# Causal attention and a quantized MLP on eight cores: softmax row sums added over tiles by VectorE and GpSimd before TensorE sums over partitions

## The chip, the cores and the metric

The kernel runs on the eight cores of one Trainium2 chip. Each core takes two of the sixteen sequences and shares nothing with the others. The time is that of the slowest core, in microseconds (us).

## The reference

```python
q, k, v = (split_heads(x @ W) for W in (Wq, Wk, Wv))     # 16 heads of 64, s = 2048, D = 1024
scores = 0.125 * einsum('bqhd,bkhd->bhqk', q, k) - 50.0 * causal
attn = softmax(scores)
out = einsum('bhqk,bkhd->bqhd', attn, v).reshape(b, s, 1024) @ Wr
x = layernorm(x + out)
gate, up = silu(bitlinear(x, w_gate)), bitlinear(x, w_up)  # inner 4096
x = layernorm(x + bitlinear(gate * up, w_down))
# bitlinear: activations rounded to 127 steps of their row's maximum,
#            weights rounded to -1, 0, 1 times their mean absolute value
```

## The kernel before

A core works through 16 pairs of heads (8 for each sequence). For each pair the queries are cut into 4 tiles of 512 (qt) and the keys into chunks of 128 (kc); two chunks make a group, 20 groups a pair, 320 in all. In each group TensorE makes transposed scores (keys on partitions, both heads side by side, [128, 1024] in PSUM), ScalarE writes their exponentials to one of four fp32 tiles `pf`, VectorE writes the bf16 low part `plo`, and TensorE multiplies values by high and low parts one group later. Every fp32 operand is a bf16 high part and a bf16 low part, so a product is three matmuls. The softmax row sums are matmuls of a column of ones with each high and low part, two heads by two parts in four column strips of one PSUM bank, `r_bank`. Projections of the next pair are filled in between, and in groups 20 to 299 the three MLP weights are read twice, once for their mean and once to be quantized (96 slots of each kind, one 128x1024 piece per group). When a query tile ends, its sums go through DRAM to be inverted and come back broadcast, and GpSimd normalises the outputs. After the attention come the output projection, the MLP and both norms, for 32 blocks of 128 rows.

Of the kernel before, what the change touches and what calls it, by code (L numbers as in the profile page):

```python
# [18 lines left out]
G_ALL = NP * NG  # L19
TAIL = 12  # L20
# [49 lines left out]
X_IN = {-1: [(0, 0, 0), (0, 0, 1)], 0: [(0, 1, 0), (0, 1, 1)], 1: [(0, 2, 0), (0, 2, 1)], 3: [(0, 3, 0), (0, 3, 1)]}  # L70
X_IN.update({NG * 7 - 4 + 5 * c + hf: [(1, c, hf)] for c in range(4) for hf in (0, 1)})
# [46 lines left out]
def build(known):  # L118
# [11 lines left out]
    mask_in = dram("mask", [128, 256], F32, "ExternalInput")  # L130
# [18 lines left out]
    mask = fixed("mask_sb", [128, 256], F32)  # L149
# [21 lines left out]
    with ExitStack() as esa:  # L171
# [6 lines left out]
        xst = [pa(f"xst{i}", [128, 4 * 512], F32) for i in (0, 1)]  # L178
# [17 lines left out]
        rcp = [pa(f"rcp{i}", [128, 512], F32) for i in range(2)]  # L196
# [3 lines left out]
        onf = pa("onf", [128, 512], F32)  # L200
    with ExitStack() as esb:
        def pb(name, shape, dtype, **kw):
            return esb.enter_context(nc.sbuf_tensor(name, shape, dtype, **kw)).ap()
        wrh = pb("wrh", [128, DC * D], BF16)
        wrl = pb("wrl", [128, DC * D], BF16)
        wg = pb("wg", [128, DC * INNER], FP8)
        wu = pb("wu", [128, DC * INNER], FP8)
        zb = [pb(f"zb{i}", [128, D], F32) for i in range(5)]
        obh = [pb(f"obh{i}", [128, D], BF16) for i in range(2)]
        obl = [pb(f"obl{i}", [128, D], BF16) for i in range(2)]  # L210
        xqt = [pb(f"xqt{i}", [128, D], BF16, is_transpose_dest=True) for i in range(4)]
        xq = pb("xq", [128, D], BF16)
        xu = pb("xu", [128, D], F32)
        wd = pb("wd", [128, OC * D], FP8)
        h = pb("h", [128, INNER], F32)
        hq = pb("hq", [128, INNER], BF16)
        sg = [pb(f"sg{i}", [128, 512], F32) for i in range(2)]
        hqt = [pb(f"hqt{i}", [128, INNER], BF16, is_transpose_dest=True) for i in range(2)]
# [16 lines left out]

    rhl = pq.bitcast(BF16)


    def sync_prog(e):
        def load_x(s, c, hf):  # L240
            if (s, c) != (0, 0):
                ps, pc = (s, c - 1) if c else (0, 3)
                e.wait_ge(C["xl"], C.at("xl", (ps, pc, hf)))
            e.dma_start(out=xst[hf].rearrange("p (dh t) -> p dh t", dh=4),
                        in_=xt_in[s].rearrange("(dh p) t -> p dh t", p=128)[:, 4 * hf:4 * hf + 4,
                                                                           c * 512:(c + 1) * 512]
                        ).then_inc(C[f"xld{hf}"], C.up(f"xld{hf}", (s, c), 16))
# [21 lines left out]
        def norm(g):  # L269
            if g - 3 in ENDS:  # L270
                n, qt = ENDS[g - 3]
                e.wait_ge(C["rc"], C.at("rc", (n, qt)))
                e.dma_start(out=r_sc[qt], in_=rcp[qt % 2][0:128:32, :]).then_inc(
                    C[f"r1{qt}"], C.up(f"r1{qt}", n, 16))
            if g - 4 in ENDS:
                n, qt = ENDS[g - 4]
# [4 lines left out]
            if g - 6 in ENDS:  # L281
                n, qt = ENDS[g - 6]
# [4 lines left out]
            if g - 7 in ENDS:  # L287
                n, qt = ENDS[g - 7]
# [7 lines left out]
            if g - 11 in ENDS:  # L296
                n, qt = ENDS[g - 11]
# [6 lines left out]
        def prep(k):  # L304
# [24 lines left out]
            if prep_step(k - 4, "abs") and PREP[k - 4][2] == 31:  # L329
# [3 lines left out]
                    C["tl"], C.up("tl", m, 16))  # L333
# [39 lines left out]
        load_w(0, "k", None)  # L373
        load_w(0, "q", None)
        for g in range(-1, G_ALL + TAIL):
# [3 lines left out]
            for s, c, hf in X_IN.get(g + 1, ()) if g + 1 > -1 else ():  # L379
                load_x(s, c, hf)  # L380
# [28 lines left out]
            if g == G_ALL:  # L409
                e.wait_ge(C["av"], C.at("av", G_ALL - 1))  # L410
                e.dma_start(out=wd, in_=wf_sc[2]).then_inc(C["wdl"], C.up("wdl", 0, 16))
# [27 lines left out]
    def tensor_prog(e):  # L439
        def half_unit(u, hf):  # L440
# [7 lines left out]
            if n % 8 == 0:  # L448
                e.wait_ge(C["xl"], C.at("xl", (n // 8, c, hf)))
            for dh in range(4 * hf, 4 * hf + 4):  # L450
                ws = slice(dh * 128, dh * 128 + 128)
# [27 lines left out]
        def values(g):  # L479
            n, qt, kc0 = tile_of(g, 0)  # L480
            par = n % 2
            if kc0 == 0:
                e.wait_ge(C[f"vt{qt % 2}"], C.at(f"vt{qt % 2}", (n, qt)))
                if g > 1:
                    pn, pt = ENDS[g - 1]
                    e.wait_ge(C["oc"], C.at("oc", (pn, pt)))
                    e.wait_ge(C["rc"], C.at("rc", (pn, pt)))
            for i in (0, 1):
# [4 lines left out]
                for vt, hi in ((vh, True), (vl, True), (vh, False)):  # L493
                    for hd in (0, 1):
                        e.matmul(o_bank[64 * hd:64 * hd + 64, a:512],  # L495
# [31 lines left out]
        def gate_up(b):  # L527
# [4 lines left out]
            for ot in range(OT):  # L532
# [12 lines left out]
                i.then_inc(C["gu"], C.up("gu", (b, ot)))  # L545

# [28 lines left out]
        for b in range(NB + 1):  # L575
# [3 lines left out]
            if b < NB:  # L579
# [5 lines left out]
    def scalar_prog(e):  # L585
# [14 lines left out]
        def x_high(s, c, hf):  # L600
            e.wait_ge(C[f"xld{hf}"], C.at(f"xld{hf}", (s, c)))
            if s:
                e.wait_ge(C["pj"], C.at("pj", (7, "q", c)))
            e.activation(xh[c][:, 2048 * hf:2048 * hf + 2048], xst[hf], AF.Copy).then_inc(  # L604
                C["xh"], C.up("xh", (s, c, hf)))
# [10 lines left out]
        def exps(g, i):  # L616
# [68 lines left out]
        def slot(g):  # L685
            for u in DONE_IN.get(g - 1, ()):
                unit_high(u)
            if g - 2 in ENDS:
                row_copy(*ENDS[g - 2])
# [5 lines left out]
            for s, c, hf in X_IN.get(g, ()):  # L695
                x_high(s, c, hf)
# [9 lines left out]
        for b in range(NB + 1):  # L706
            for ot in range(OT if b < NB else 0):
# [5 lines left out]
                elif ot == 0:  # L713
                    e.wait_ge(C["on"], C.at("on", (15, 1)))
# [15 lines left out]
    def vector_prog(e):  # L730
# [9 lines left out]
        def x_low(s, c, hf):  # L740
            e.wait_ge(C["xh"], C.at("xh", (s, c, hf)))
            e.tensor_tensor(xl[c][:, 2048 * hf:2048 * hf + 2048], xst[hf], xh[c][:, 2048 * hf:2048 * hf + 2048],
                            ALU.subtract).then_inc(C["xl"], C.up("xl", (s, c, hf)))

        def masked(g, i):
            n, qt, kc = tile_of(g, i)
            if kc >= 4 * qt:
# [3 lines left out]
                e.tensor_tensor(v, v, mask.rearrange("p (h c) -> p h c", h=2), ALU.add).then_inc(  # L751
# [9 lines left out]

        def out_copy(n, qt):
            e.wait_ge(C["av"], C.at("av", NG * n + LAST_OF[qt]))
            if n:
                e.wait_ge(C["on"], C.at("on", (n - 1, qt)))
# [12 lines left out]
        def prep(k):  # L778
# [4 lines left out]
            if prep_step(k - 6, "abs") and PREP[k - 6][2] == 31:  # L783
                m = PREP[k - 6][1]
                mc, sc = mcol[:, m:m + 1], scol[:, m:m + 1]
                e.wait_ge(C["tl"], C.at("tl", m))
# [125 lines left out]
        def slot(g):  # L912
            for u in DONE_IN.get(g - 1, ()):
                unit_low(u)
            if g - 2 in ENDS:
                out_copy(*ENDS[g - 2])
            if 0 <= g < G_ALL:
# [4 lines left out]
            if g - 5 in ENDS:  # L922
                row_inv(*ENDS[g - 5])
            for s, c, hf in X_IN.get(g, ()):
                x_low(s, c, hf)
# [11 lines left out]
        for b in range(NB + 1):  # L937
            for ot in range(OT if b < NB else 0):
# [32 lines left out]
    def pool_prog(e):  # L971
# [7 lines left out]
        def out_norm(n, qt):  # L979
# [22 lines left out]

        for g in range(-1, G_ALL + TAIL):
            for m, w in W_IN.get(g, ()):
# [3 lines left out]
            if g - 9 in ENDS:  # L1008
                out_norm(*ENDS[g - 9])
# [33 lines left out]
```

## Time and profile before

| | before |
|---|---|
| median of three runs | 3748.4 us |
| lowest and highest run | 3716.47 and 3755.49 us |
| the profiled execution | 3721.21 us, its span 3719.7 us |
| TensorE busy | 3625.6 us (97%) |
| VectorE busy | 1965.4 us (53%) |
| ScalarE busy | 1504.7 us (40%) |
| GpSimd busy | 570.0 us (15%) |
| mean granted TensorE clock, eight cores | 0.994 to 0.998 |

An engine's busy time is the sum of its instructions. In the profile's names PE is TensorE, DVE is VectorE, ACT is ScalarE and POOL is GpSimd. The attention takes roughly the first 2075 us of the span; GpSimd works only there.

### The profile page before, as it was taken

The numbers are of one execution on the slowest core, as the hardware profiler recorded it, in microseconds if no ns is written. First come the engines' busy times: TensorE is split into PE (matmuls) and PEld (weight loads), VectorE is DVE, ScalarE is ACT, GpSimd is POOL, SyncE is SP. The second block draws the span as 40 slices with busy tenths as digits, with TensorE's granted clock in tenths as the row PEclk, the third lists the DMA queues.
The fourth block names the chain that finished last, engine by engine and source line by source line (L and its number), as shares of the span: only waits on it lengthen the run. The fifth ranks groups of instructions, "written<-read, shape, count | busy, mean of one in ns | idle before, by whom it ended". The sixth has DMA issues, their size and how long they took to land.

```text
span 3719.7 us, 61352 instructions; the slowest of 8 cores (3698.1 to 3719.7 us)
## 1 busy us (share of the span) xinstructions
PE 3625.6 (97%) x22243; PEld 1560.6 (42%) x22528; DVE 1965.4 (53%) x2984; ACT 1504.7 (40%) x1806; POOL 570.0 (15%) x340
## 2 busy tenths in 40 slices
PE   7999999999999999999999899999999999999998
PEld 3444434443334444444443344444444444444443
DVE  4454577545766455765555534444444444444444
ACT  3355455555555555554333322232222322222222
POOL 0111065202444223531121000000000000000000
PEclk9999999999999999999999999999999999999999
DMA  4155465444654544533116312212332122221321
GB/s 124 36 129 126 67 146 139 125 118 98 178 139 126 131 83 113 156 103 98 43 50 197 89 40 63 63 36 59 63 63 59 37 61 63 63 54 41 63 51 43
DMA packets 455016, 328.63 MB, mean 88 GB/s; under 512 B 366272, under 2 KB 395456, under 8 KB 454080
## 3 DMA queue, kind: packets, MB, share of 16 engines
q1 hardware_dynamic: 454720, 324.69, 36.2%
q8 instruction: 185, 3.03, 0.4%
q14 instruction: 111, 0.91, 0.1%
HBM read 214.76 MB, written 51.12 MB: 71 GB/s over the span
## 4 chain that ended last, share of the span: by engine, by line
PE 93%; issue 2%; DVE 2%; DMA 1%; ACT 1%; SPq 0%; another core or an unknown queue 0%; DVEq 0%; ACTq 0%
PE bank L454 25%; PE sbank L542 12%; PE sbank L543 12%; PE bank L558 12%; PE bank L495 10%; PE sbank L475 10%; PE bank L523 9%; PE bank L504 3%; PE bank L506 1%; DMA xst<-xt 1%; DVE plo L759 1%; ACT pf L627 1%; DMA r_sc<-rcp 0%; ACT xh L604 0%; SPq L265 0%
## 5 line engine op out<-in xcount | busy, mean ns | idle before, releaser
L759 DVE TENSOR_TENSOR plo<-pf 128x1024 bf16<-128x1024 f32 (+3 forms) x640 | 757.6, 1224 | 484.1 <-ACT pf L627 483.9
L627 ACT ACTIVATE pf<-sbank,negC 128x1024 f32<-128x1024 f32 (+3 forms) x640 | 596.4, 983 | 658.2 <-DVE sbank L751 355.6
L542 PE MATMUL sbank<-wg,xqt 128*128 128x512 fp8e4 x2048 | 779.0, 380 | 13.7 <-DVE h L945 9.1
L543 PE MATMUL sbank<-wu,xqt 128*128 128x512 fp8e4 x2048 | 779.0, 380 | 0.0
L945 DVE TENSOR_TENSOR h<-sbank,sg 128x512 f32<-128x512 f32 x256 | 177.0, 691 | 692.4 <-ACT sg L715 692.3
L558 PE MATMUL bank<-wd,hqt 128*128 128x512 fp8e4 x2048 | 447.2, 379 | 1.1 <-DVE zb L859 1.1
L715 ACT ACTIVATE sg<-sbank,cg 128x512 f32<-128x512 f32 x256 | 175.7, 687 | 584.5 <-PE sbank L543 584.1
L542 PEld LDWEIGHTS sbank<-wg,xqt 128*128 128x128 bf16 x2048 | 200.9, 98 | 260.0 <-issue 20.4
L543 PEld LDWEIGHTS sbank<-wu,xqt 128*128 128x128 bf16 x2048 | 201.0, 98 | 241.9 <-issue 3.2
L558 PEld LDWEIGHTS bank<-wd,hqt 128*128 128x128 bf16 x2048 | 200.2, 98 | 243.1 <-issue 1.6
L495 PE MATMUL bank<-pf,vh 128*64 128x512 bf16 (+3 forms) x1280 | 237.3, 367 | 9.7 <-DVE ocp L766 9.7
L999 POOL TENSOR_TENSOR pq<-pw,magic 128x1024 fp8e4<-128x1024 f32 x96 | 201.0, 2101 | 216.2 <-DVE pw L797 216.2
L475 PE MATMUL sbank<-qh,kh 64*128 64x512 bf16 (+3 forms) x1280 | 226.1, 350 | 7.1 <-ACT pf L627 5.2
L495 PE MATMUL bank<-pf,vl 128*64 128x512 bf16 (+3 forms) x1280 | 229.6, 355 | 0.0
L475 PE MATMUL sbank<-ql,kh 64*128 64x512 bf16 (+3 forms) x1280 | 222.8, 344 | 0.0
L495 PE MATMUL bank<-plo,vh 128*64 128x512 bf16 (+3 forms) x1280 | 220.9, 347 | 0.0
L475 PE MATMUL sbank<-qh,kl 64*128 64x512 bf16 (+3 forms) x1280 | 219.7, 344 | 0.0
L454 PE MATMUL bank<-xl,whk 128*128 128x512 bf16 x512 | 195.1, 381 | 13.1 <-issue 10.0
L454 PE MATMUL bank<-xl,whq 128*128 128x512 bf16 x511 | 193.7, 379 | 12.5 <-issue 12.1
L985 POOL TENSOR_TENSOR onf<-ocp,rb 128x512 f32<-128x512 f32 x64 | 104.9, 1639 | 623.5 <-DMA rb<-ri_sc 623.5
L454 PE MATMUL bank<-xl,whv 128*128 128x512 bf16 x512 | 196.0, 383 | 3.6 <-issue 0.5
L523 PE MATMUL bank<-wrl,obh 128*128 128x512 bf16 x512 | 194.0, 379 | 5.0 <-DVE zb L811 2.6
(111 smaller groups left out, 5019.5 us busy)
## 6 DMA issues: line engine op xcount, KB each, us to landing
pw<-wf SPq DMA_DIRECT2D x192, 512.0 KB, 5.6
wst<-wp SPq DMA_DIRECT2D x45, 512.0 KB, 5.7
xst<-xt SPq DMA_DIRECT2D x16, 1024.0 KB, 7.3
rb<-ri_sc SPq DMA_DIRECT2D x128, 128.0 KB, 4.9
zb<-x SPq DMA_DIRECT2D x32, 512.0 KB, 5.8
y<-zb SPq DMA_DIRECT2D x32, 512.0 KB, 6.1
wf_sc<-pq SPq DMA_DIRECT2D x96, 128.0 KB, 5.2
oth_sc<-onh SPq DMA_DIRECT2D x64, 128.0 KB, 3.0
```

The costliest lines, as they stand in the source:

```text
L454: i = e.matmul(bank[4 + k % 2], wt[w][:, ws], xt[c][:, xs], start=dh == 0 and wt is wh and xt is xh, stop=dh == 7 and wt is wl)
L475: m = e.matmul(s_bank[i][:, 512 * hd + a:512 * hd + 512], kt[par][r, ks], qv[par][r, qs], start=kt is kh and qv is qh, stop=kt is kl)
L495: e.matmul(o_bank[64 * hd:64 * hd + 64, a:512], vt[par][:, kc * 128 + 64 * hd:kc * 128 + 64 * hd + 64], high_view(ip, hd, a) if hi else pl ...
L523: i = e.matmul(bank[4 + jt], ot[r][:, ps], wt[:, cs], start=pr == 0 and wt is wrh and ot is obh, stop=pr == DC - 1 and ot is obl)
L542: e.matmul(bank[bg], xqt[b % 4][:, dh * 128:dh * 128 + 128], wg[:, ws], start=dh == 0, stop=dh == 7)
L543: i = e.matmul(bank[bg + 1], xqt[b % 4][:, dh * 128:dh * 128 + 128], wu[:, ws], start=dh == 0, stop=dh == 7)
L558: i = e.matmul(bank[6 + jt], hqt[b % 2][:, oc * 128:oc * 128 + 128], wd[:, oc * D + jt * 512:oc * D + jt * 512 + 512], start=oc == 0, stop ...
L627: e.activation(two(pf[ip], a), two(s_bank[i], a), AF.Exp, bias=negC, scale=0.125).then_inc(C["ex"], C.up("ex", (g, i)))
L715: e.activation(sg[ot % 2], bank[2 * (ot % 2)], AF.Silu, scale=cg[:, b:b + 1]).then_inc(C["sg"], C.up("sg", (b, ot)))
L759: e.tensor_tensor(two(plo[ip], a), two(pf[ip], a), hv, ALU.subtract).then_inc(C["lo"], C.up("lo", (g, i)))
L945: e.tensor_tensor(hs, bank[2 * (ot % 2) + 1], sg[ot % 2], ALU.mult).then_inc(C["hm"], C.up("hm", (b, ot)))
L999: e.tensor_tensor(pq[:, i % 4 * 1024:i % 4 * 1024 + 1024], pw[(k - 2) % 5], magic.broadcast_to([128, 1024]), ALU.subtract, saturate=False) ...
```

## The change

The row-sum matmuls in each group are gone. VectorE adds the first exponential tile of each group to `acc_v` and GpSimd adds the second to `acc_g`, both in fp32; at the end of a query tile GpSimd adds the two into `tot`, VectorE writes the low part `totl`, and TensorE sums `tot`'s high part and `totl` over partitions with four matmuls, three groups later. An exponential of ScalarE now waits, before it writes its `pf` buffer again, for the sum of two groups earlier as well. The chain that inverts the sums starts two groups later. The normalised output is written over its input, which with smaller x staging (quarters in place of halves, in two buffers) and one buffer `rcp` makes room for the new tiles. The mask is stored once and broadcast over the two heads. At the end of the attention the last row sums stand inside the first block of the MLP.

```diff
-X_IN = {-1: [(0, 0, 0), (0, 0, 1)], 0: [(0, 1, 0), (0, 1, 1)], 1: [(0, 2, 0), (0, 2, 1)], 3: [(0, 3, 0), (0, 3, 1)]}
-X_IN.update({NG * 7 - 4 + 5 * c + hf: [(1, c, hf)] for c in range(4) for hf in (0, 1)})
+X_IN = {g: [(0, c, p) for p in range(4)] for g, c in ((-1, 0), (0, 1), (1, 2), (3, 3))}
+X_IN.update({NG * 7 - 5 + 5 * c + p: [(1, c, p)] for c in range(4) for p in range(4)})
...
-        xst = [pa(f"xst{i}", [128, 4 * 512], F32) for i in (0, 1)]
+        xst = [pa(f"xst{i}", [128, 2 * 512], F32) for i in (0, 1)]
...
-        rcp = [pa(f"rcp{i}", [128, 512], F32) for i in range(2)]
+        rcp = pa("rcp", [128, 512], F32)
...
-        onf = pa("onf", [128, 512], F32)
+        acc_v = pa("acc_v", [128, 1024], F32)
+        acc_g = pa("acc_g", [128, 1024], F32)
+        tot = pa("tot", [128, 1024], F32)
+        totl = pa("totl", [128, 1024], BF16)
...
@@ tensor_prog, values @@
                 first, last = kc == 0, kc == 4 * qt + 3
                 for vt, hi in ((vh, True), (vl, True), (vh, False)):
                     for hd in (0, 1):
-                        e.matmul(o_bank[64 * hd:64 * hd + 64, a:512],
+                        m = e.matmul(o_bank[64 * hd:64 * hd + 64, a:512],
                                  vt[par][:, kc * 128 + 64 * hd:kc * 128 + 64 * hd + 64],
                                  high_view(ip, hd, a) if hi else plo[ip][:, 512 * hd + a:512 * hd + 512],
                                  start=first and vt is vh and hi, stop=last and not hi)
-            for i in (0, 1):
-                kc = kc0 + i
-                a, ip = qk_cols(qt, kc), (2 * g + i) % 4
-                first, last = kc == 0, kc == 4 * qt + 3
-                for hd in (0, 1):
-                    e.matmul(r_bank[64 * hd:64 * hd + 32, a:512], ones_bf, high_view(ip, hd, a),
-                             start=first, stop=last)
-                    m = e.matmul(r_bank[64 * hd + 32:64 * hd + 64, a:512], ones_bf,
-                                 plo[ip][:, 512 * hd + a:512 * hd + 512], start=first, stop=last)
             m.then_inc(C["av"], C.up("av", g))
+
+        def row_sums(n, qt):
+            e.wait_ge(C["tl"], C.at("tl", (n, qt)))
+            if n or qt:
+                pn, pt = (n, qt - 1) if qt else (n - 1, 3)
+                e.wait_ge(C["rc"], C.at("rc", (pn, pt)))
+            for hd in (0, 1):
+                e.matmul(r_bank[64 * hd:64 * hd + 32, :], ones_bf, tot_high(hd), start=True, stop=True)
+                m = e.matmul(r_bank[64 * hd + 32:64 * hd + 64, :], ones_bf, totl[:, 512 * hd:512 * hd + 512],
+                             start=True, stop=True)
+            m.then_inc(C["rw"], C.up("rw", (n, qt)))
 
...
         for g in range(G_ALL + 1):
+            if g - 3 in ENDS:
+                row_sums(*ENDS[g - 3])
             if g < G_ALL:
                 scores(g)
...
@@ scalar_prog, exps and row_copy @@
             if g >= 2:
                 e.wait_ge(C["av"], C.at("av", g - 2))
+                if i == 0:
+                    e.wait_ge(C["sv"], C.at("sv", g - 2))
+                else:
+                    e.wait_ge(C["sp"], C.at("sp", g - 2))
             elif (g, i) in ((0, 0), (0, 1), (1, 0)):
                 e.wait_ge(C["wl"], C.at("wl", (0, "q")))
             e.activation(two(pf[ip], a), two(s_bank[i], a), AF.Exp, bias=negC, scale=0.125).then_inc(
                 C["ex"], C.up("ex", (g, i)))
 
         def row_copy(n, qt):
-            e.wait_ge(C["av"], C.at("av", NG * n + LAST_OF[qt]))
-            if n or qt >= 2:
-                pn, pt = (n, qt - 2) if qt >= 2 else (n - 1, qt + 2)
+            e.wait_ge(C["rw"], C.at("rw", (n, qt)))
+            if n or qt:
+                pn, pt = (n, qt - 1) if qt else (n - 1, 3)
                 e.wait_ge(C[f"r1{pt}"], C.at(f"r1{pt}", pn))
-            e.activation(rcp[qt % 2], r_bank, AF.Copy).then_inc(C["rc"], C.up("rc", (n, qt)))
+            e.activation(rcp, r_bank, AF.Copy).then_inc(C["rc"], C.up("rc", (n, qt)))
...
@@ vector_prog @@
+        def sum_tile(g):
+            n, qt, kc = tile_of(g, 0)
+            a, ip = qk_cols(qt, kc), 2 * g % 4
+            if kc == 0:
+                if g:
+                    e.wait_ge(C["tt"], C.at("tt", ENDS[g - 1]))
+                e.tensor_copy(acc_v, pf[ip]).then_inc(C["sv"], C.up("sv", g))
+            else:
+                e.wait_ge(C["sv"], C.at("sv", g - 1))
+                e.tensor_tensor(two(acc_v, a), two(acc_v, a), two(pf[ip], a), ALU.add).then_inc(
+                    C["sv"], C.up("sv", g))
+
+        def tot_low(n, qt):
+            hv = tot.bitcast(BF16).rearrange("p (h c two) -> p h c two", h=2, two=2)[:, :, :, 1]
+            e.wait_ge(C["tt"], C.at("tt", (n, qt)))
+            if n or qt:
+                pn, pt = (n, qt - 1) if qt else (n - 1, 3)
+                e.wait_ge(C["rw"], C.at("rw", (pn, pt)))
+            e.tensor_tensor(two(totl, 0), two(tot, 0), hv, ALU.subtract).then_inc(C["tl"], C.up("tl", (n, qt)))
+
...
             if g - 2 in ENDS:
                 out_copy(*ENDS[g - 2])
+                tot_low(*ENDS[g - 2])
             if 0 <= g < G_ALL:
                 masked(g, 0)
                 masked(g, 1)
                 low(g, 0)
                 low(g, 1)
-            if g - 5 in ENDS:
-                row_inv(*ENDS[g - 5])
-            for s, c, hf in X_IN.get(g, ()):
-                x_low(s, c, hf)
+                sum_tile(g)
+            if g - 7 in ENDS:
+                row_inv(*ENDS[g - 7])
+            for s, c, p in X_IN.get(g, ()):
+                x_low(s, c, p)
...
@@ gpsimd_prog @@
             e.wait_ge(C["oc"], C.at("oc", (n, qt)))
-            if (n, qt) != (0, 0):
-                e.wait_ge(C["ol"], C.at("ol", (n, qt - 1) if qt else (n - 1, 3)))
-            e.tensor_tensor(onf, ocp[qt], rb[par], ALU.mult).then_inc(C["on"], C.up("on", (n, qt)))
+            o = ocp[qt]
+            e.tensor_tensor(o, o, rb[par], ALU.mult).then_inc(C["on"], C.up("on", (n, qt)))
             e.wait_ge(C["on"], C.at("on", (n, qt)))
             if n or qt >= 2:
                 e.wait_ge(C[f"so{par}"], C.at(f"so{par}", (n, qt - 2) if qt >= 2 else (n - 1, qt + 2)))
-            e.tensor_copy(onh[par], onf).then_inc(C["oh"], C.up("oh", (n, qt)))
+            e.tensor_copy(onh[par], o).then_inc(C["oh"], C.up("oh", (n, qt)))
             e.wait_ge(C["oh"], C.at("oh", (n, qt)))
-            e.tensor_tensor(onl[par], onf, onh[par], ALU.subtract).then_inc(C["ol"], C.up("ol", (n, qt)))
+            e.tensor_tensor(onl[par], o, onh[par], ALU.subtract).then_inc(C["ol"], C.up("ol", (n, qt)))
+
+        def sum_tile(g):
+            n, qt, kc = tile_of(g, 1)
+            a, ip = qk_cols(qt, kc), (2 * g + 1) % 4
+            e.wait_ge(C["ex"], C.at("ex", (g, 1)))
+            if kc == 1:
+                if g:
+                    e.wait_ge(C["tt"], C.at("tt", ENDS[g - 1]))
+                if a:
+                    e.memset(acc_g.rearrange("p (h c) -> p h c", h=2)[:, :, 0:a], 0.0).then_inc(
+                        C["sz"], C.up("sz", g))
+                e.tensor_copy(two(acc_g, a), two(pf[ip], a)).then_inc(C["sp"], C.up("sp", g))
+            else:
+                e.wait_ge(C["sp"], C.at("sp", g - 1))
+                if kc == 3 and qt == 0:
+                    e.wait_ge(C["sz"], C.at("sz", g - 1))
+                e.tensor_tensor(two(acc_g, a), two(acc_g, a), two(pf[ip], a), ALU.add).then_inc(
+                    C["sp"], C.up("sp", g))
+
+        def sum_all(n, qt):
+            g = NG * n + LAST_OF[qt]
+            e.wait_ge(C["sp"], C.at("sp", g))
+            e.wait_ge(C["sv"], C.at("sv", g))
+            if n or qt:
+                pn, pt = (n, qt - 1) if qt else (n - 1, 3)
+                e.wait_ge(C["rw"], C.at("rw", (pn, pt)))
+            e.tensor_tensor(tot, acc_v, acc_g, ALU.add).then_inc(C["tt"], C.up("tt", (n, qt)))
 
         def prep(k):
             if prep_step(k - 2, "q"):
@@ -1001,12 +1075,16 @@
                     C["pp"], C.up("pp", (m, i)))
 
         for g in range(-1, G_ALL + TAIL):
+            if 0 <= g < G_ALL:
+                sum_tile(g)
+            if g in ENDS:
+                sum_all(*ENDS[g])
             for m, w in W_IN.get(g, ()):
                 w_low(m, w)
             if g in PREP_NO:
                 prep(PREP_NO[g])
-            if g - 9 in ENDS:
-                out_norm(*ENDS[g - 9])
+            if g - 11 in ENDS:
+                out_norm(*ENDS[g - 11])
```

## Rows read from the trace of the kernel before

**Rows 1.** The chain that ended last, its shares of the span by line (page, part 4).

```profile
PE bank L454 25%; PE sbank L542 12%; PE sbank L543 12%; PE bank L558 12%; PE bank L495 10%; PE sbank L475 10%; PE bank L523 9%; PE bank L504 3%; PE bank L506 1%; DMA xst<-xt 1%; DVE plo L759 1%; ACT pf L627 1%; DMA r_sc<-rcp 0%; ACT xh L604 0%; SPq L265 0%
```

**Rows 2.** Single lines: minimum/median/maximum duration in ns, first and last start in us.

```profile
L759 DVE TENSOR_TENSOR plo<-pf x640: 409/1218/3157, 36.9 to 2070.6; 128x1024 bf16<-128x1024 f32 x160
...
L797 DVE TENSOR_SCALAR pw<-pw x96: 676/685/2639, 460.8 to 1619.7; 128x1024 f32<-128x1024 f32 x96
...
L985 POOL TENSOR_TENSOR onf<-ocp,rb x64: 1258/1292/2342, 121.6 to 2104.5; 128x512 f32<-128x512 f32 x64
...
L999 POOL TENSOR_TENSOR pq<-pw,magic x96: 1887/1895/2972, 469.8 to 1622.3; 128x1024 fp8e4<-128x1024 f32 x96
```

**Rows 3.** Timeline, 1100 to 1120 us, of VectorE and GpSimd: start, duration (us).

```profile
1100.85 2.09 DVE L759 TENSOR_TENSOR plo<-pf 128x1024 bf16<-128x1024 f32 x2 [0.88 <-ACT pf L627]
...
1112.24 4.73 POOL L999 TENSOR_TENSOR pq<-pw,magic 128x1024 fp8e4<-128x1024 f32 x2
...
1113.97 4.08 DVE L759 TENSOR_TENSOR plo<-pf 128x1024 bf16<-128x1024 f32 x2 [3.68 <-ACT pf L627]
```

More of the change, by code:

```diff
@@ L19 @@
 G_ALL = NP * NG
-TAIL = 12
+TAIL = 15
 GROUPS = [(qt, j) for qt in range(4) for j in range(2 * qt + 2)]
@@ L129, in build @@
     wf_in = dram("wf", [3, 128, 32 * 1024], F32, "ExternalInput")
-    mask_in = dram("mask", [128, 256], F32, "ExternalInput")
+    mask_in = dram("mask", [128, 128], F32, "ExternalInput")
     y_out = dram("y", [SEQS * S, D], F32, "ExternalOutput")
@@ L147, in fixed @@
         return nc.alloc_sbuf_tensor(name, shape, dtype).ap()
-    mask = fixed("mask_sb", [128, 256], F32)
+    mask = fixed("mask_sb", [128, 128], F32)
     ones_bf = fixed("ones_bf", [128, 32], BF16)
@@ L213, in build @@
         xu = pb("xu", [128, D], F32)
+        sg = [pb(f"sg{i}", [128, 512], F32) for i in range(2)]
         wd = pb("wd", [128, OC * D], FP8)
@@ L216, in build @@
         hq = pb("hq", [128, INNER], BF16)
-        sg = [pb(f"sg{i}", [128, 512], F32) for i in range(2)]
         hqt = [pb(f"hqt{i}", [128, INNER], BF16, is_transpose_dest=True) for i in range(2)]
@@ L234, in high_view, with tot_high, load_x @@
         return pf[i].bitcast(BF16).rearrange("p (h c two) -> p h c two", h=2, two=2)[:, hd, a:512, 1]
+    def tot_high(hd):
+        return tot.bitcast(BF16).rearrange("p (h c two) -> p h c two", h=2, two=2)[:, hd, :, 1]
     rhl = pq.bitcast(BF16)
     def sync_prog(e):
[L240 to L245, printed above, removed]
+        def load_x(s, c, p):
+            if (s, c, p) > (0, 0, 1):
+                before = (s, c, p - 2) if p >= 2 else (s, c - 1, p + 2) if c else (0, 3, p + 2)
+                e.wait_ge(C["xl"], C.at("xl", before))
+            e.dma_start(out=xst[p % 2].rearrange("p (dh t) -> p dh t", dh=2),
+                        in_=xt_in[s].rearrange("(dh p) t -> p dh t", p=128)[:, 2 * p:2 * p + 2,
                                                                            c * 512:(c + 1) * 512]
-                        ).then_inc(C[f"xld{hf}"], C.up(f"xld{hf}", (s, c), 16))
+                        ).then_inc(C[f"xld{p % 2}"], C.up(f"xld{p % 2}", (s, c, p), 16))
         def load_w(m, w, prev):
@@ L269, in norm @@
         def norm(g):
-            if g - 3 in ENDS:
-                n, qt = ENDS[g - 3]
+            if g - 5 in ENDS:
+                n, qt = ENDS[g - 5]
                 e.wait_ge(C["rc"], C.at("rc", (n, qt)))
-                e.dma_start(out=r_sc[qt], in_=rcp[qt % 2][0:128:32, :]).then_inc(
+                e.dma_start(out=r_sc[qt], in_=rcp[0:128:32, :]).then_inc(
                     C[f"r1{qt}"], C.up(f"r1{qt}", n, 16))
-            if g - 4 in ENDS:
-                n, qt = ENDS[g - 4]
+            if g - 6 in ENDS:
+                n, qt = ENDS[g - 6]
                 e.wait_ge(C[f"r1{qt}"], C.at(f"r1{qt}", n))
@@ L280, in norm @@
                     C[f"r2{qt}"], C.up(f"r2{qt}", n, 16))
-            if g - 6 in ENDS:
-                n, qt = ENDS[g - 6]
+            if g - 8 in ENDS:
+                n, qt = ENDS[g - 8]
                 e.wait_ge(C["rr"], C.at("rr", (n, qt)))
@@ L286, in norm @@
                     C[f"r3{qt}"], C.up(f"r3{qt}", n, 16))
-            if g - 7 in ENDS:
-                n, qt = ENDS[g - 7]
+            if g - 9 in ENDS:
+                n, qt = ENDS[g - 9]
                 e.wait_ge(C[f"r3{qt}"], C.at(f"r3{qt}", n))
@@ L295, in norm @@
                         C[f"r4{qt % 2}"], C.up(f"r4{qt % 2}", (n, qt), 16))
-            if g - 11 in ENDS:
-                n, qt = ENDS[g - 11]
+            if g - 13 in ENDS:
+                n, qt = ENDS[g - 13]
                 e.wait_ge(C["ol"], C.at("ol", (n, qt)))
@@ L332, in prep @@
                 e.dma_start(out=mrow, in_=tot_sc[m:m + 1, :].broadcast_to([128, 128])).then_inc(
-                    C["tl"], C.up("tl", m, 16))
+                    C["ml"], C.up("ml", m, 16))
             if prep_step(k - 3, "q"):
@@ L373, in sync_prog @@
         load_w(0, "k", None)
+        load_x(0, 0, 2)
+        load_x(0, 0, 3)
         load_w(0, "q", None)
@@ L378, in sync_prog @@
                     transpose_v(u[0], u[2])
-            for s, c, hf in X_IN.get(g + 1, ()) if g + 1 > -1 else ():
-                load_x(s, c, hf)
+            for s, c, p in X_IN.get(g + 1, ()):
+                load_x(s, c, p)
             if g + 1 in W_IN and g >= 0:
@@ L410, in sync_prog @@
                 e.wait_ge(C["av"], C.at("av", G_ALL - 1))
+                e.wait_ge(C["tt"], C.at("tt", (15, 3)))
                 e.dma_start(out=wd, in_=wf_sc[2]).then_inc(C["wdl"], C.up("wdl", 0, 16))
@@ L447, in half_unit @@
                     e.wait_ge(C["wl"], C.at("wl", (n, w)))
-            if n % 8 == 0:
-                e.wait_ge(C["xl"], C.at("xl", (n // 8, c, hf)))
             for dh in range(4 * hf, 4 * hf + 4):
+                if n % 8 == 0 and dh % 2 == 0:
+                    e.wait_ge(C["xl"], C.at("xl", (n // 8, c, dh // 2)))
                 ws = slice(dh * 128, dh * 128 + 128)
@@ L484, in values @@
                 if g > 1:
-                    pn, pt = ENDS[g - 1]
-                    e.wait_ge(C["oc"], C.at("oc", (pn, pt)))
-                    e.wait_ge(C["rc"], C.at("rc", (pn, pt)))
+                    e.wait_ge(C["oc"], C.at("oc", ENDS[g - 1]))
             for i in (0, 1):
@@ L525, in out_proj, with gate_up @@
             i.then_inc(C["wr"], C.up("wr", (b, jt)))
-        def gate_up(b):
+        def gate_up(b, last_rows=False):
             e.wait_ge(C["xt"], C.at("xt", b))
@@ L545, in gate_up @@
                 i.then_inc(C["gu"], C.up("gu", (b, ot)))
+                if last_rows and ot == 1:
+                    row_sums(15, 3)
         def down(b):
@@ L578, in tensor_prog @@
                 out_proj(b + 1, 1)
-            if b < NB:
+            if b == 0:
+                gate_up(0, True)
+            elif b < NB:
                 gate_up(b)
@@ L598, in unit_high, with x_high @@
             e.activation(dst, b, AF.Copy).then_inc(C["ph"], C.up("ph", u))
-        def x_high(s, c, hf):
-            e.wait_ge(C[f"xld{hf}"], C.at(f"xld{hf}", (s, c)))
+        def x_high(s, c, p):
+            e.wait_ge(C[f"xld{p % 2}"], C.at(f"xld{p % 2}", (s, c, p)))
             if s:
                 e.wait_ge(C["pj"], C.at("pj", (7, "q", c)))
-            e.activation(xh[c][:, 2048 * hf:2048 * hf + 2048], xst[hf], AF.Copy).then_inc(
-                C["xh"], C.up("xh", (s, c, hf)))
+            e.activation(xh[c][:, 1024 * p:1024 * p + 1024], xst[p % 2], AF.Copy).then_inc(
+                C["xh"], C.up("xh", (s, c, p)))
         def w_high(m, w):
@@ L671, in scale_x @@
             e.wait_ge(C["sx"], C.at("sx", b))
+            if b == 0:
+                e.wait_ge(C["vt0"], C.at("vt0", (15, 2)))
+                e.wait_ge(C["vt1"], C.at("vt1", (15, 3)))
             if b:
@@ L687, in slot @@
                 unit_high(u)
-            if g - 2 in ENDS:
-                row_copy(*ENDS[g - 2])
+            if g - 4 in ENDS:
+                row_copy(*ENDS[g - 4])
             if 0 <= g < G_ALL:
@@ L694, in slot @@
                 w_high(0, "v")
-            for s, c, hf in X_IN.get(g, ()):
-                x_high(s, c, hf)
+            for s, c, p in X_IN.get(g, ()):
+                x_high(s, c, p)
             for m, w in W_IN.get(g, ())[g == -1:]:
@@ L712, in scalar_prog @@
                     e.wait_ge(C["hm"], C.at("hm", (b, ot - 2) if ot >= 2 else (b - 1, ot + 6)))
-                elif ot == 0:
-                    e.wait_ge(C["on"], C.at("on", (15, 1)))
                 e.activation(sg[ot % 2], bank[2 * (ot % 2)], AF.Silu, scale=cg[:, b:b + 1]).then_inc(
@@ L738, in unit_low, with x_low @@
             e.tensor_tensor(lo, b, hi, ALU.subtract).then_inc(C["pl"], C.up("pl", u))
[L740 to L743, printed above, removed]
+        def x_low(s, c, p):
+            xs = slice(1024 * p, 1024 * p + 1024)
+            e.wait_ge(C["xh"], C.at("xh", (s, c, p)))
+            e.tensor_tensor(xl[c][:, xs], xst[p % 2], xh[c][:, xs], ALU.subtract).then_inc(
+                C["xl"], C.up("xl", (s, c, p)))
         def masked(g, i):
@@ L750, in masked @@
                 e.wait_ge(C["sc"], C.at("sc", (g, i)))
-                e.tensor_tensor(v, v, mask.rearrange("p (h c) -> p h c", h=2), ALU.add).then_inc(
+                e.tensor_tensor(v, v, mask.unsqueeze(1).broadcast_to([128, 2, 128]), ALU.add).then_inc(
                     C["mk"], C.up("mk", (g, i)))
@@ L764, in out_copy @@
             if n:
-                e.wait_ge(C["on"], C.at("on", (n - 1, qt)))
+                e.wait_ge(C["ol"], C.at("ol", (n - 1, qt)))
             e.tensor_copy(ocp[qt], o_bank).then_inc(C["oc"], C.up("oc", (n, qt)))
@@ L785, in prep @@
                 mc, sc = mcol[:, m:m + 1], scol[:, m:m + 1]
-                e.wait_ge(C["tl"], C.at("tl", m))
+                e.wait_ge(C["ml"], C.at("ml", m))
                 e.tensor_reduce(mc, mrow, AX, ALU.add).then_inc(C["m1"], C.up("m1", m))
@@ L898, in quant_h @@
                 e.wait_ge(C[f"ht{q // 2}"], C.at(f"ht{q // 2}", b - 1))
+            if (b, q) == (0, 0):
+                e.wait_ge(C["ol"], C.at("ol", (15, 3)))
             e.tensor_scalar(hq[:, cs], h[:, cs], -MAGIC, None, ALU.add).then_inc(C["hq"], C.up("hq", (b, q)))
@@ L921, in slot @@
                 low(g, 1)
-            if g - 5 in ENDS:
-                row_inv(*ENDS[g - 5])
-            for s, c, hf in X_IN.get(g, ()):
-                x_low(s, c, hf)
+                sum_tile(g)
+            if g - 7 in ENDS:
+                row_inv(*ENDS[g - 7])
+            for s, c, p in X_IN.get(g, ()):
+                x_low(s, c, p)
             if g in PREP_NO:
@@ L944, in vector_prog @@
                     e.wait_ge(C["hq"], C.at("hq", (b - 1, 3)))
+                elif ot == 0:
+                    e.wait_ge(C["sp"], C.at("sp", G_ALL - 1))
+                    e.wait_ge(C["ol"], C.at("ol", (15, 0)))
                 e.tensor_tensor(hs, bank[2 * (ot % 2) + 1], sg[ot % 2], ALU.mult).then_inc(
@@ L1032 @@
     base = dict(wp=np.ascontiguousarray(wp), wr=np.ascontiguousarray(wr), wf=np.ascontiguousarray(wf),
-                mask=np.ascontiguousarray(np.concatenate([mask, mask], axis=1)))
+                mask=mask)
     in_maps = []
```

## The prediction

> Between the first and last VectorE low parts the kernel spends 2034 us on 320 groups of two key tiles, 6.36 us each [rows 2], and TensorE sets that pace: the chain of waits is almost all TensorE. The row sums hold 4% of it, about 149 us [rows 1]. The change takes them all away and brings back 64 sets of four; an old set cost 149/640 or 0.23 us, so with their gaps I allow 20 us. Net gain on TensorE is 130 us, so a group could run in about 5.95 us. The smaller first x piece may save some 5 us of start.
>
> What is added goes to VectorE and GpSimd, both reading SBUF. These two don't run freely side by side: two low parts took 2.09 us with GpSimd idle (twice the median is 2.44), and 4.08 us beside two GpSimd passes that stretched from 3.8 to 4.73 us [rows 2, 3]. The pair of times is close to that of one after the other; at best I allow 10 to 20% of overlap.
>
> Demand per group, with tiles trimmed to 85% of full on average. VectorE: two low parts at 1.22 us, trimmed 2.1; the new sum, the same size, about 1.1; the low part of the total 0.25. GpSimd: 512 columns took 1.29 us, so 1024 are about 2.5, trimmed 2.1; the joining sum every fifth group 0.5; the old normalisation 0.8. Together 6.8 us. In the 96 groups that quantize weights, the clamp of 0.69 and the pass of 1.90 make it 9.4 [rows 2].
>
> With 15% of overlap that is 5.9 and 8.2 us; with gaps I take 6.15 and 8.1. Sum: 224 groups gain 0.2 us each, 45 us; 96 groups lose 1.7 us each, 165 us; net 120 us lost, less 5 at the start, on about 3735 us. The exponentials pass on the delay, since each now waits for the sums of two groups earlier before its buffer is reused.
>
> The strongest way to the other side: the additions overlap well or fit between the other passes, TensorE still sets the pace, and the 130 us show in full, ending at 3605 us.
>
> I predict 3850 us, range 3640 to 3980, with chances of 0.25 faster, 0.08 the same and 0.67 slower.

## The result and the profile after

| | before | after |
|---|---|---|
| median | 3733.28 us (4 runs) | 4133.62 us (4 runs) |
| ratio, 95% interval | | 1.107, 1.098 to 1.116 |
| first to last start of the VectorE low parts (the attention) | 2034 us | 2447 us |
| VectorE busy | 1965.4 us (53%) | 3039.0 us (74%) |
| GpSimd busy | 570.0 us (15%) | 1517.4 us (37%) |
| TensorE busy | 3625.6 us (97%) | 3665.0 us (89%) |
| mean granted TensorE clock | 0.994 to 0.998 | 0.951 to 0.954 |

The kernel became 400 us slower. In the two profiled executions the spans differ by 413 us (3719.7 and 4132.3 us), and all of it lies in the attention. Some executions of every kernel, one of the four after among them (4486.14 us), show a lower granted clock on the cores of a die and take longer: ratios, intervals and means leave them out. The page after: engines, the span in 40 slices, and the chain that ended last by line.

```profile
PE 3665.0 (89%) x20224; PEld 1569.3 (38%) x20224; DVE 3039.0 (74%) x3384; ACT 1492.5 (36%) x1822; POOL 1517.4 (37%) x740
...
DVE  4999999999999998999999975444444444444444
...
POOL 1565577665577755677655541000000000000000
PEclk8999988899988999988999989999999999999999
...
PE 60%; DVE 22%; issue 8%; ACT 5%; DMA 2%; POOL 2%; DVEq 0%; ACTq 0%; SPq 0%; POOLq 0%
PE sbank L551 11%; PE sbank L552 11%; PE bank L569 10%; PE bank L463 10%; DVE plo L780 8%; PE bank L532 8%; PE bank L502 6%; PE sbank L484 5%; DVE acc_v L792 5%; ACT pf L646 3%; DVE acc_v L789 2%; POOL tot L1065 1%; DVE rsi L815 1%; DVE pw L838 1%; DMA r_sc<-rcp 1%
```

The row-sum lines of [rows 1] are gone from the chain, but VectorE has entered it with 22% of the span. It is 90% busy or more in nearly every slice of the attention, and TensorE's granted clock dips where TensorE waits.

Single lines after, as in [rows 2]: minimum/median/maximum in ns, first and last start in us.

```profile
L780 DVE TENSOR_TENSOR plo<-pf x640: 418/1571/3429, 40.7 to 2487.3; 128x1024 bf16<-128x1024 f32 x160
...
L792 DVE TENSOR_TENSOR acc_v<-acc_v,pf x256: 676/1212/3398, 61.0 to 2488.2; 128x1024 f32<-128x1024 f32 x96, 128x512 f32<-128x512 f32 x32
...
L815 DVE TENSOR_TENSOR rsi<-rsm x64: 151/567/2315, 137.4 to 2516.7; 128x8 f32<-128x8 f32 x64
...
L807 DVE COPY ocp<-bank x64: 671/678/693, 82.4 to 2497.4; 128x512 f32<-128x512 f32 x64
...
L772 DVE TENSOR_TENSOR sbank<-sbank,mask_sb x256: 407/417/433, 38.9 to 2484.4; 128x256 f32<-128x256 f32 x128
...
L1065 POOL TENSOR_TENSOR tot<-acc_v,acc_g x64: 2346/2363/3393, 61.8 to 2489.1; 128x1024 f32<-128x1024 f32 x64
```

The addition over 8 columns before:

```profile
L774 DVE TENSOR_TENSOR rsi<-rsm x64: 152/159/1229, 94.5 to 2096.7; 128x8 f32<-128x8 f32 x64
```

The shortest times are those of before, the medians of VectorE's passes between SBUF tiles are not. A pass over 8 columns (`rsi`) has a minimum of 151 ns and a median of 567, before 159. Passes that take one tensor from PSUM (`ocp`, the mask) are untouched.

The timeline after, of VectorE and then of GpSimd (start, duration in us), beside [rows 3]:

```profile
1149.73 5.98 DVE L780 TENSOR_TENSOR plo<-pf 128x1024 bf16<-128x1024 f32 x2
1155.64 1.52 DVE L789 COPY acc_v<-pf 128x1024 f32<-128x1024 f32 x1
1157.08 1.85 DVE L815 TENSOR_TENSOR rsi<-rsm 128x8 f32<-128x8 f32 x1
...
1165.34 0.67 DVE L807 COPY ocp<-bank 128x512 f32<-128x512 f32 x1
```
```profile
1149.22 2.58 POOL L1024 TENSOR_TENSOR wlv<-wst,whv 128x1024 bf16<-128x1024 f32 x1
1151.76 2.87 POOL L1073 TENSOR_TENSOR pq<-pw,magic 128x1024 fp8e4<-128x1024 f32 x1
1154.58 2.03 POOL L1050 COPY acc_g<-pf 128x1024 f32<-128x1024 f32 x1
1156.58 2.33 POOL L1073 TENSOR_TENSOR pq<-pw,magic 128x1024 fp8e4<-128x1024 f32 x1
```

GpSimd works without a gap, and two low parts that need 2.4 us alone take 5.98. The pass over 8 columns starts at 1157.08 and ends at 1158.93, just as GpSimd's pass ends (1156.58 and 2.33 make 1158.91): VectorE stands still until GpSimd has finished. TensorE meets the delay most at the ends of query tiles, where it waits for VectorE to empty the output bank, and within the tiles, where the next scores wait for the exponentials. The waits of TensorE after (us in total, times, longest):

```profile
PE bank L502 <- DVE ocp L807: 188.3, 59, 12.0
PE sbank L484 <- ACT pf L646: 159.0, 114, 5.5
PE bank L502 <- DVE plo L780: 25.8, 18, 2.4
```

The first two of them before:

```profile
PE bank L495 <- DVE ocp L766: 9.7, 3, 5.6
...
PE sbank L475 <- ACT pf L627: 5.2, 8, 2.7
```

The longest after, 12.0 us, ends with the `ocp` copy of 1165.34 in the timeline above. None of the waits of VectorE, TensorE or ScalarE after is put down to GpSimd. The largest sum of VectorE's waits in the attention is for ScalarE's exponentials:

```profile
DVE plo L780 <- ACT pf L646: 149.4, 158, 7.0
```

### The profile page after: what moved, and what is told of

Read it like the earlier page. It is cut to its first block, busy times and chain, and to the rows that moved or that the text cites. A ratio compares the mean times of both kernels' runs of the same rounds, so it can differ in the third digit from the quotient of the medians.

```text
span 4132.3 us, 59900 instructions; the slowest of 8 cores (4122.6 to 4132.3 us)
## 1 busy us (share of the span) xinstructions
PE 3665.0 (89%) x20224; PEld 1569.3 (38%) x20224; DVE 3039.0 (74%) x3384; ACT 1492.5 (36%) x1822; POOL 1517.4 (37%) x740
## 4 chain that ended last, share of the span: by engine, by line
PE 60%; DVE 22%; issue 8%; ACT 5%; DMA 2%; POOL 2%; DVEq 0%; ACTq 0%; SPq 0%; POOLq 0%
PE sbank L551 11%; PE sbank L552 11%; PE bank L569 10%; PE bank L463 10%; DVE plo L780 8%; PE bank L532 8%; PE bank L502 6%; PE sbank L484 5%; DVE acc_v L792 5%; ACT pf L646 3%; DVE acc_v L789 2%; POOL tot L1065 1%; DVE rsi L815 1%; DVE pw L838 1%; DMA r_sc<-rcp 1%
## 5 line engine op out<-in xcount | busy, mean ns | idle before, releaser
L780 DVE TENSOR_TENSOR plo<-pf 128x1024 bf16<-128x1024 f32 (+3 forms) x640 | 1189.9, 1899 | 150.3 <-ACT pf L646 149.4
L1055 POOL TENSOR_TENSOR acc_g<-acc_g,pf 128x1024 f32<-128x1024 f32 (+2 forms) x256 | 574.3, 2243 | 758.9 <-ACT pf L646 756.9
L792 DVE TENSOR_TENSOR acc_v<-acc_v,pf 128x1024 f32<-128x1024 f32 (+1 forms) x256 | 417.4, 1631 | 0.0
L1073 POOL TENSOR_TENSOR pq<-pw,magic 128x1024 fp8e4<-128x1024 f32 x96 | 241.1, 2511 | 40.4 <-DVE pw L838 40.4
L502 PE MATMUL bank<-pf,vl 128*64 128x512 bf16 (+3 forms) x1280 | 249.1, 379 | 0.0
L502 PE MATMUL bank<-plo,vh 128*64 128x512 bf16 (+3 forms) x1280 | 241.5, 372 | 0.0
L484 PE MATMUL sbank<-qh,kl 64*128 64x512 bf16 (+3 forms) x1280 | 239.2, 367 | 0.0
L463 PE MATMUL bank<-xh,whv 128*128 128x512 bf16 x512 | 203.3, 397 | 25.6 <-DVE xl L763 25.6
L502 PEld LDWEIGHTS bank<-pf,vh 128*64 128x64 bf16 x1280 | 77.3, 111 | 391.3 <-issue 367.8
L463 PE MATMUL bank<-xh,whk 128*128 128x512 bf16 x512 | 202.3, 395 | 21.9 <-DVE ql L758 21.9
```

The source lines that it names most:

```text
L463: i = e.matmul(bank[4 + k % 2], wt[w][:, ws], xt[c][:, xs], start=dh == 0 and wt is wh and xt is xh, stop=dh == 7 and wt is wl)
L484: m = e.matmul(s_bank[i][:, 512 * hd + a:512 * hd + 512], kt[par][r, ks], qv[par][r, qs], start=kt is kh and qv is qh, stop=kt is kl)
L502: m = e.matmul(o_bank[64 * hd:64 * hd + 64, a:512], vt[par][:, kc * 128 + 64 * hd:kc * 128 + 64 * hd + 64], high_view(ip, hd, a) if hi els ...
L780: e.tensor_tensor(two(plo[ip], a), two(pf[ip], a), hv, ALU.subtract).then_inc(C["lo"], C.up("lo", (g, i)))
L792: e.tensor_tensor(two(acc_v, a), two(acc_v, a), two(pf[ip], a), ALU.add).then_inc(C["sv"], C.up("sv", g))
L1055: e.tensor_tensor(two(acc_g, a), two(acc_g, a), two(pf[ip], a), ALU.add).then_inc(C["sp"], C.up("sp", g))
```

## The experiments

Theory 1: while GpSimd works, VectorE's passes on SBUF nearly stand still, and the additions of GpSimd carry the loss. Theory 2: VectorE is simply overfilled by its own new passes. Theory 3: the new waits, of the exponentials for GpSimd's sums and at the ends of tiles, carry it.

**Without GpSimd's additions**

```diff
 # scalar_prog, exps
-                else:
-                    e.wait_ge(C["sp"], C.at("sp", g - 2))
...
 # gpsimd_prog
...
+        e.memset(acc_g, 0.0).then_inc(C["sp"], C.up("sp", 0))
         for g in range(-1, G_ALL + TAIL):
-            if 0 <= g < G_ALL:
-                sum_tile(g)
             if g in ENDS:
                 sum_all(*ENDS[g])
```

> The kernel after without the 320 additions of GpSimd (the sums are then of every other key chunk); VectorE keeps all its new passes, and TensorE, ScalarE and the rest stay as they are. Theory 1 (sharing: a VectorE pass on SBUF nearly stands still while GpSimd works): VectorE's own passes at their shortest times come to about 1480 us of the attention, so without most of GpSimd's passes TensorE sets the pace again: 3600 to 3690 us, and a low part of the exponentials falls from 1899 ns on average to 1250 to 1350. Theory 2 (VectorE is overfilled by its own new passes): it still has all of them, so the time stays above 4000 us. Theory 3 (the new wait of the exponentials for GpSimd's sums): the wait is gone, the time falls as in theory 1.

The joining sum adds a tile of zeros. Measured: 3781 us (mean of three runs, 3769 to 3793), ratio to before 1.012 (1.007 to 1.018). The low parts:

```profile
L778 DVE TENSOR_TENSOR plo<-pf 128x1024 bf16<-128x1024 f32 (+3 forms) x640 | 841.2, 1354 | 246.8 <-ACT pf L644 246.5
```

Of the 400 us, 352 go with these 320 passes, and the low part falls from 1899 to 1354 ns on average. Theory 2 as stated falls, as VectorE kept all its own passes. But the time is 90 us above the top of theory 1's range: something of the change costs time without them.

**GpSimd's additions detached**

```diff
 # gpsimd_prog, added to the kernel above
+            if 0 <= g < G_ALL:
+                cols = qk_cols(*tile_of(g, 1)[1:])
+                e.wait_ge(C["ex"], C.at("ex", (g, 1)))
+                e.wait_ge(C["sp"], C.at("sp", g))
...
+                e.tensor_tensor(two(acc_g, cols), two(acc_g, cols), two(acc_g, cols), ALU.add).then_inc(
+                    C["sp"], C.up("sp", g + 1))
```

> The same as the run without GpSimd's additions, but GpSimd adds a tile of its own to itself once a group, with the same widths as the real additions; no exponential waits for it and it reads no exponential. (The sums are again of every other key chunk.) Theory 1: as the kernel after, 4050 to 4180 us, low parts 1800 to 1950 ns. Theory 3: only waiting matters, so as without the additions, 3600 to 3700 us.

Measured: 4112.48 us (one run). GpSimd's passes and VectorE's low parts:

```profile
L1065 POOL TENSOR_TENSOR acc_g<-acc_g 128x1024 f32<-128x1024 f32 (+1 forms) x320 | 635.3, 1985 | 849.7 <-ACT pf L644 843.9 <-POOL tot L1045 1.2
...
L778 DVE TENSOR_TENSOR plo<-pf 128x1024 bf16<-128x1024 f32 (+3 forms) x640 | 1151.1, 1838 | 169.3 <-ACT pf L644 169.0
```

No exponential waits for these additions and they touch no exponential, yet 331 of the 352 us are back. The waits for the exponentials' buffers are thus not the main part, and neither is a conflict over the same tile. The joining sum at the end of a tile still stands behind these additions on GpSimd. But in this trace too no wait of VectorE is put down to GpSimd, and TensorE waits 0.7 us for it in all. Theory 3 falls for the main part: it is the running of GpSimd that costs.

**All additions on VectorE**

```diff
+    def totals(n, qt):
+        return (tot, acc_v, acc_g)[(4 * n + qt) % 3]
...
 # vector_prog, sum_tile
+            for i in (0, 1):
+                n, qt, kc = tile_of(g, i)
+                a, ip, acc1 = qk_cols(qt, kc), (2 * g + i) % 4, totals(n, qt)
...
+                    e.tensor_tensor(two(acc1, a), two(acc1, a), two(pf[ip], a), ALU.add).then_inc(
+                        C["sv"], C.up("sv", (g, i)))
...
 # gpsimd_prog
-            if 0 <= g < G_ALL:
-                sum_tile(g)
-            if g in ENDS:
-                sum_all(*ENDS[g])
```

> VectorE adds both tiles of a group into one accumulator, the sum of two accumulators on GpSimd falls away, GpSimd has only its old work. Theory 1: VectorE's passes at their shortest are then about 1800 us, with 120 to 200 us of stretch beside the old GpSimd work: close to TensorE's pace, 3620 to 3760 us although VectorE does 256 additions more. Theory 2: more passes on the overfilled engine, 4300 us or more.

Measured: 3917.48 us median, ratio to before 1.049 (1.044 to 1.054). The page and the low parts:

```profile
PE 3633.1 (93%) x20224; PEld 1560.8 (40%) x20224; DVE 2781.2 (71%) x3704; ACT 1493.3 (38%) x1822; POOL 596.6 (15%) x340
...
L781 DVE TENSOR_TENSOR plo<-pf 128x1024 bf16<-128x1024 f32 (+3 forms) x640 | 795.8, 1284 | 135.2 <-ACT pf L647 134.7 <-issue 0.4
```

More work on VectorE made the kernel 216 us faster than after, against theory 2. It missed theory 1's range too: with passes hardly stretched (1284 ns), VectorE alone is now nearly full, busy for 1739 of the 1900 us from 100 to 2000 us.

**Before, with few row sums**

```diff
 # before, values: in place of the loop over both tiles of every group
+            if kc0 == 0:
+                ip = 2 * g % 4
+                for hd in (0, 1):
+                    e.matmul(r_bank[64 * hd:64 * hd + 32, :], ones_bf, high_view(ip, hd, 0),
+                             start=True, stop=True)
+                    m = e.matmul(r_bank[64 * hd + 32:64 * hd + 64, :], ones_bf,
+                                 plo[ip][:, 512 * hd:512 * hd + 512], start=True, stop=True)
```

> The kernel before with the row-sum matmuls of the first key chunk of each query tile only (256 in place of 2560, so the sums leave out the other chunks); nothing is added. It prices what the change takes from TensorE, net: the prediction's 130 us gives 3590 to 3615 us. If the row sums had hidden behind other waits, the time stays above 3680 us.

Measured: 3616.99 and 3632.95 us, mean 3625, just above the range and 110 us under the kernel before on the same chip (mean of six runs 3735 us); two runs are too few for an interval. The gain on TensorE is real, a little smaller than the 130 us forecast.

**Without VectorE's additions**

```diff
 # scalar_prog, exps
-                if i == 0:
-                    e.wait_ge(C["sv"], C.at("sv", g - 2))
-                else:
+                if i == 1:
                     e.wait_ge(C["sp"], C.at("sp", g - 2))
...
 # vector_prog, slot
                 low(g, 1)
-                sum_tile(g)
...
```

> The kernel after without VectorE's additions of the first tile of each group (the sums are then of every other key chunk); GpSimd keeps all its additions, the joining sums and the low parts of the totals stay. Theory 1 with its queue: GpSimd's passes only cost TensorE's time once VectorE has no slack left. VectorE's own passes at their shortest are about 1160 us here, with 550 to 700 us of stretch beside GpSimd, below TensorE's 1930 us: 3680 to 3800 us, low parts 1700 to 1900 ns. If the two engines' additions were independent costs, this run would stand as far under the kernel after (4133 us) as VectorE's share alone, near 3950 us.

The joining sum adds a constant tile. Measured: 3821.54 and 3823.04 us, ratio to before 1.027 (1.025 to 1.029), just above the range. The low parts:

```profile
L778 DVE TENSOR_TENSOR plo<-pf 128x1024 bf16<-128x1024 f32 (+3 forms) x640 | 1179.4, 1883 | 196.3 <-ACT pf L644 195.7
```

They are stretched as much as after (1883 against 1899 ns), but the kernel is 311 us faster. A stretched pass thus need not cost TensorE's time: here VectorE still has slack to stretch into (it is busy for 1667 of the 1900 us from 100 to 2000 us, after for 1778).

**Without any additions inside a tile**

```diff
 # from the kernel without GpSimd's additions
 # scalar_prog, exps
-                if i == 0:
-                    e.wait_ge(C["sv"], C.at("sv", g - 2))
...
 # vector_prog, slot
                 low(g, 1)
-                sum_tile(g)
...
```

> The kernel after without the additions of either engine inside a tile; the joining sum on GpSimd, the low part of the total, the row-sum matmuls three groups later, the later inversion chain, the x quarters and all the new waits at the ends of query tiles stay (the sums are constants). It prices everything of the change except the additions themselves. Expected within 40 us of the kernel before with few row sums (3617 us in its fastest run): 3610 to 3660 us. If the new waits at the ends of the tiles carry the 150 us that are left without GpSimd's additions (3781 against 3617 us), it stays near 3750 us instead.

Measured: 3682.52 and 3694.31 us, mean 3688, between the two expectations. The low parts and TensorE's wait at the ends of tiles:

```profile
L776 DVE TENSOR_TENSOR plo<-pf 128x1024 bf16<-128x1024 f32 (+3 forms) x640 | 891.2, 1432 | 321.8 <-ACT pf L642 321.5
...
PE bank L502 <- DVE ocp L791: 67.7, 18, 7.4
```

In the kernel before with few row sums that wait is 14.9 us. This run and the one without VectorE's additions are from another chip, where the kernel before took 3722 us (mean of five runs). Against the kernel before of its own chip this one is 34 us faster, the one with few row sums 110 us. So some 76 us of the change lie in what surrounds the additions: the joining sum, the low part of the total and the waits at the ends of tiles. Which of these it is, was not separated.

## Why the prediction was wrong in size

The prediction said slower, 3850 us with a range of 3640 to 3980; the kernel took 4133.62 us, a loss of 400 us where 115 were forecast.

**The main cause.** While VectorE and GpSimd both have a pass between SBUF tiles under way, the two together get hardly more done than one alone. So their passes nearly add up, and in the attention they take more than TensorE's time. With GpSimd's 320 additions left out and all of VectorE's kept, the kernel took 3781 us; with GpSimd adding an unrelated tile to itself in their place, for which no exponential waits, 4112 us. After the change the low part of the exponentials takes 1899 ns on average, before it took 1224.

This agrees with the Trainium skill, page "SBUF — State Buffer", section "SBUF: two separate sides": the port pair that VectorE and GpSimd share is "an exclusive lock, not a bandwidth split", and a VectorE pass with two SBUF inputs contends for it with a GpSimd pass that reads SBUF. The trace shows both halves: an addition of 8 columns took 1.85 us in place of 0.15 and ended with GpSimd's pass, and the mask pass, which has one of its tensors in PSUM, stayed at a median of 417 ns.

The start and duration of every pass in the trace after give the whole of it. Of the 2447 us of the attention both engines are in an SBUF pass for 1371 us. Their passes are stretched by 1244 us in all beyond their shortest durations (887 us on VectorE, 357 on GpSimd), which is 91% of that time. 48 mask passes lie wholly beside GpSimd's passes, and their median is 418 ns. VectorE's clamp and its copy into `acc_v` read a single SBUF tensor and are stretched as well: 0.68 us alone, 2.4 and 1.5 us at the median wholly beside GpSimd.

**The budget.** Take each pass at its shortest time (about 1.2 us for a low part or a VectorE addition of full width, 2.35 for one of GpSimd's, 0.68 for the clamp, and so on, with the trimmed widths), and add up the SBUF passes of both engines over the attention. VectorE has about 280 us of passes from PSUM besides. TensorE alone needs about 1945 us, the attention of the kernel before with few row sums (the row-sum matmuls of the first key chunk of each query tile only, 256 in place of 2560).

| kernel | VectorE, SBUF | GpSimd | sum | attention measured | whole kernel |
|---|---|---|---|---|---|
| before | 808 | 476 | 1284 | 2034 | 3735 |
| before, few row sums | 808 | 476 | 1284 | 1945 | 3625 |
| after, no additions | 884 | 626 | 1510 | 1997 | 3688 (other chip) |
| after, VectorE's additions only | 1204 | 626 | 1830 | 2095 | 3781 |
| after, GpSimd's additions only | 884 | 1166 | 2050 | 2135 | 3822 (other chip) |
| all additions on VectorE | 1524 | 476 | 2000 | 2225 | 3917 |
| after | 1204 | 1166 | 2370 | 2447 | 4134 |

All in us, the first three columns estimates worked out from shortest durations. On the other chip the kernel before took 3722 us. Up to a sum of about 1500 TensorE nearly sets the pace. In the four kernels with a larger sum the attention lies between the sum and the sum with the 280 us of PSUM passes on top (1830 and 2110 around 2095, 2050 and 2330 around 2135, 2000 and 2280 around 2225, 2370 and 2650 around 2447).

**Which step failed.** The prediction listed the passes of both engines between SBUF tiles in each group: 6.8 us where no weights are quantized, 9.4 where they are, one after the other. Over 224 and 96 groups that is 2426 us, and by the shortest durations it is 2370: for the passes that it names the list was right. It then took off an overlap, called 15% (its 5.9 and 8.2 us are 13% less), and with gaps took 6.15 and 8.1 us. For the attention that is 2109 us of passes, and 2155 with the gaps. The trace after has 2153 us in which either engine is in an SBUF pass, so the overlap was 9% of the shortest durations, and this term missed by 44 us. That it came so near is in part luck: up to 123 of the 217 us are VectorE's own passes, each of which begins some 0.07 us before the last one has ended. The step that failed is the gaps: 46 us allowed, and 294 us in which neither engine is in an SBUF pass. In 145 of them VectorE works on tensors in PSUM with GpSimd idle (the mask, the output copies, the low parts of the projections: 280 us in all, which the list left out), and in 149 both are idle, VectorE mostly waiting for an exponential (149.4 us of waits over the attention).

The low parts count the groups (two each); after, in a stretch of 200 us with no quantizing, and in one with it:

```profile
L780 DVE TENSOR_TENSOR plo<-pf x58: 691/1252/3429, 900.7 to 1097.8; 128x1024 bf16<-128x1024 f32 x42, 128x768 bf16<-128x768 f32 x6, 128x512 bf16<-128x512 f32 x5, 128x256 bf16<-128x256 f32 x5
```
```profile
L780 DVE TENSOR_TENSOR plo<-pf x47: 691/2568/3384, 500.6 to 697.8; 128x1024 bf16<-128x1024 f32 x32, 128x768 bf16<-128x768 f32 x5, 128x512 bf16<-128x512 f32 x5, 128x256 bf16<-128x256 f32 x5
...
L1073 POOL TENSOR_TENSOR pq<-pw,magic x20: 1889/2608/2879, 524.9 to 688.1; 128x1024 fp8e4<-128x1024 f32 x20
```

58 low parts are 29 groups, 6.9 us each: 6.1 with an SBUF pass on either engine, against 5.9 forecast, and 0.8 without, against 0.25. From 500 to 700 us there are 47 low parts, 8.5 us a group, with 20 of 23.5 groups quantizing: 7.7 and 0.8 us, where the forecast's mix is 7.9 and no gap at all. Before, 200 us with quantizing (500 to 700) and without (700 to 900) gave 67 and 64 low parts, 6.0 and 6.2 us a group. So the 224 ordinary groups did not gain 0.2 us each but lost about 0.7, and the 96 others lost 2.5 or more in place of 1.7. Both terms stood in the trace of before: VectorE's PSUM passes come to 280 us there too, and of 265 us with both engines in an SBUF pass 245 are stretch.

**What adds up to 400 us.** Each kernel is taken against the mean of the kernel before on its own chip. Without most of the row-sum matmuls the kernel before is 110 us faster. What surrounds the additions (the joining sum, the low part of the total, the waits at the ends of tiles) costs 76 us (changed kernel without additions: 34 us faster). VectorE's additions alone cost 80 and GpSimd's alone 134; both together cost another 218. That makes 398 us. The terms rest on two or three runs each, and single runs lie up to 12 us off their mean. The last and largest term is the meeting of the two: either one alone fits in large part into VectorE's slack. The prediction had the loss as a limit of capacity of the two engines together, the right mechanism, with too little time per group.

**The clock.** The prediction left it out. The kernel after and the kernel before with few row sums run 20,224 matmuls each, but TensorE was busy for 3665.0 and 3553.6 us. The granted clock is 0.89 on average in the stretch from 500 to 700 us, where TensorE works 153.5 of 200 us, and 1.00 in that stretch before, where it works 196.6. The same matmuls thus took 111 us longer at the lower clock. What this adds to the time of the kernel no run separates: while VectorE and GpSimd set the pace, a slower TensorE may be hidden behind them.

**The waits.** The new wait of the exponentials costs little by itself: with additions on GpSimd that no exponential waits for, the time was within 21 us of the kernel after.

**The smaller first piece of x.** Forecast to save 5 us of start. The first low part starts at 40.7 us after and at 36.9 before: no gain.

**The other side.** The prediction's way to a faster kernel was that TensorE's 130 us show in full, 3605 us; it needed room on VectorE and GpSimd. 110 us can be had (3625 us), but only with the additions gone.

## What to carry to other kernels

Before work is moved from TensorE to VectorE and GpSimd, add the SBUF passes of both at their shortest times, as if they were one engine, and VectorE's PSUM passes too. Where the sum reaches the pace of the bottleneck, expect these two engines to set the time. In the four kernels here in which it did, the attention took more than the SBUF passes alone and less than these with the PSUM passes. Idle shares of 47% and 85% were not two reserves but one, and smaller than either: in the attention at most 1945 less 1284, 661 us. If an addition must go to one of them, VectorE is the cheaper: it takes 1.21 us where GpSimd takes 2.35 and holds up VectorE for most of them, and giving it all additions made the changed kernel 216 us faster.

## What was not expected of the hardware

- A VectorE pass over 8 columns, 151 ns alone, had a median of 567 ns and a maximum of 2315: the wait can be as long as a whole GpSimd pass (2346 ns for the joining sum) and does not shrink with the pass that waits.
- GpSimd's passes stretch too, by up to about 1 us at a time, somewhat less than a full-width VectorE pass (1.2 us): the conversion of weights has a minimum of 1889 ns, a median of 2608 and a maximum of 2879 in the stretch shown.
- The full-width sum of two fp32 tiles took GpSimd 2346 ns at the shortest, and the median of VectorE's additions is 1212 ns, a factor of 1.94. The Trainium skill, page "GPSIMD Engine Reference", section "Elementwise — side-by-side cycle accounting", has 1.96 for an add of twice that size; the trace agrees.
- TensorE's granted clock fell below 1 with waits of a few us each (mean 0.951 to 0.954 against 0.994 to 0.998), and the same matmuls took 111 us longer than in the kernel before with few row sums.
